# The queries' halves copied in exchanged order for the relative tiles, and two taps of every pooled unit on TensorE

## The edit

After the high half of a query group is made, ScalarE copies it into a second buffer with the image's rows and columns exchanged (`turn`), and the same for the low half (`turn_low`); twelve copies in all, six in each layer. Kind 0 then reads the exchanged copy with consecutive tokens. In layer 2 kind 1 comes first (`KINDS`). In layer 0 all nine units do two taps on TensorE instead of 2, 2, 2, 2, 1, 0, 0, 2, 2, and the sixteen relative tiles fall in units 4 and 5, eight in each, instead of 4, 6 and 6 in units 4 to 6. Buffers move to make room, and layer 2's projection weights are loaded behind the placements. Its core:

```diff
 PE_TAPS = 2
-PE_TAPS_OF_UNIT = (2, 2, 2, 2, 1, 0, 0, 2, 2)
+PE_TAPS_OF_UNIT = (2,) * 9
...
         q3, k3 = ([piece(kb_memory, 2 * i + a) for a in range(2)] for i in range(2))
+        wproj16 = wproj_memory[:, :].bitcast(F16)
+        turned = {0: [piece(values16, a) for a in range(2)], 2: [piece(stage16, 0), piece(wproj16, 0)]}
         q16 = {0: [piece(ka_memory, a, GH * TOK) for a in range(2)], 2: [piece(qfull16, a) for a in range(2)]}
...
         pads = [m.rearrange("p (r c) -> p r c", c=PAD)
-                for m in (wproj_memory[:, :], ka_memory[:, GH * TOK + 2 * CH * TOK:].bitcast(F32))]
+                for m in (wproj_memory[:, 0:PAD * PAD], ka_memory[:, GH * TOK + 2 * CH * TOK:].bitcast(F32))]
...
         rstd = probs[:, 1, 2:4, :].rearrange("p h n -> p (h n)")
-        pe_taps = [vbias[:, 0:PE_TAPS * P].rearrange("p (i n) -> p i n", n=P),
-                   taps_memory[:, 0, :, :], taps_memory[:, 1, :, :]]
+        pe_taps = [m.rearrange("p (i n) -> p i n", n=P)
+                   for m in (vbias[:, 0:PE_TAPS * P], wproj_memory[:, PAD * PAD:PAD * PAD + PE_TAPS * P],
+                             wproj_memory[:, PAD * PAD + PE_TAPS * P:])]
         pooled = vgroup[:, :, :].rearrange("p t n -> p (t n)")
...
-        REL_STEPS = {4: range(0, 4), 5: range(4, 10), 6: range(10, 16)}
+        REL_STEPS = {4: range(0, 8), 5: range(8, 16)}
         GAIN_AFTER_TAP, LOW_AFTER_TAP, REL_AFTER_TAP = 1, 5, 6
...
         REL_TILES = 2 * SIDE // 4
+        KINDS = {0: (0, 1), 2: (1, 0)}
+
+        def kind_and_index(l, m):
+
+            return KINDS[l][m // (SIDE // 4)], m % (SIDE // 4)
+
...
             def place_rel_high(l):
-                for kind in range(2):
-                    sp.wait_ge(L[l]["rel_hi"], (kind + 1) * SIDE // 4)
+                for n, kind in enumerate(KINDS[l]):
+                    sp.wait_ge(L[l]["rel_hi"], (n + 1) * SIDE // 4)
                     place_rel(sp, l, kind, 0)
...
             sp.wait_ge(L[0]["x_done"], CH * NHALF)
-            load_proj(2, 1)
             for n, (t, g) in enumerate(PLAIN_UNITS[2]):
...
                 place_high(2, t, g, n)
+            load_proj(2, 1)
             sp.wait_ge(L[2]["prep_read"], PREP_TILES[2])
...
                             pe.wait_ge(lay["table_lo"], 1)
-                            pe.wait_ge(lay["lo"], CH)
+                            pe.wait_ge(turned_ready, 2 * CH)
                         if n == rel_tiles(u)[0]:
...
-                kind, i = m // (SIDE // 4), m % (SIDE // 4)
+                kind, i = kind_and_index(l, m)
                 for p in range(4):
...
                     for a, b in PRODUCTS:
-                        q = q16[l][b].rearrange("p g (h w) -> p g h w", w=SIDE)
-                        q = q[:, :, :, pos] if kind == 0 else q[:, :, pos, :]
+                        source = q16[l][b] if kind else turned[l][b]
+                        q = source.rearrange("p g (i s) -> p g i s", s=SIDE)[:, :, pos, :]
                         last = mm(o, rel_tab[:, a, kind, GH * (SIDE - 1 - pos):GH * (2 * SIDE - 1 - pos)], q,
...
                     n = REL_AT[l] + m
+                    if kind_and_index(l, m) == (0, 0):
+                        pe.wait_ge(turned_ready, 4 * CH)
                     pe.wait_ge(lay["prep_read"], max(n - 5, NHALF * CH))
...
+            def turn(dst, src):
+
+                nc.scalar.activation(dst.rearrange("p (w h) -> p w h", h=SIDE),
+                                     src.rearrange("p (h w) -> p w h", w=SIDE), ACT.Copy)\
+                    .then_inc(turned_ready, 1)
+
+            def turn_low(l, g):
+
+                act.wait_ge(L[l]["lo"], g + 1)
+                turn(turned[l][1][:, g, :], q16[l][1][:, g, :])
+
             def pooled_qkv():
...
                             .then_inc(lay["vt_read"], 1)
+                    if 2 <= u < 2 + CH:
+                        turn_low(0, u - 2)
                     if 1 <= u <= units:
...
                         high(u - 1)
+                    if 1 <= u <= CH:
+                        turn(turned[0][0][:, u - 1, :], target(u - 1))
                     if u == CH - 1:
...
                     if l == 2 and n == CH:
+                        turn_low(2, CH - 1)
                         relative(l)
...
                     nc.scalar.activation(half_of(l, t, g, n, 0), kfull[g % 2], ACT.Copy).then_inc(lay["hi"], 1)
+                    if l == 2 and n < CH:
+                        turn(turned[2][0][:, g, :], kfull[g % 2])
+                        if n >= 1:
+                            turn_low(2, n - 1)
...
                         dve.wait_ge(lay["lo"], before[-1] + 1)
+                    if l == 2 and before and before[-1] < CH:
+                        dve.wait_ge(turned_ready, 2 * CH + (2 * before[-1] if before[-1] else 1))
                     for c in range(NHALF):
```

More of the change, by code:

```diff
@@ L100, in build @@
         arena = sb("arena", [P, CH * 3 * C + KT * P])
-        wproj_memory = sb("wproj", [P, PAD * PAD])
-        taps_memory = sb("taps_memory", [P, 2, PE_TAPS, P])
+        wproj_memory = sb("wproj", [P, PAD * PAD + 2 * PE_TAPS * P])
         qfull = sb("qfull", [P, CH, TOK])
@@ L267, in build @@
         prepared = sem("prepared")
-        rel_done = sem("rel_done")
+        turned_ready = sem("turned_ready")
         out_written = sem("out_written")
@@ L583, in place_rel_low @@
             def place_rel_low(l):
-                for kind in range(2):
-                    pool.wait_ge(L[l]["prep_read"], REL_AT[l] + (kind + 1) * SIDE // 4)
+                for n, kind in enumerate(KINDS[l]):
+                    pool.wait_ge(L[l]["prep_read"], REL_AT[l] + (n + 1) * SIDE // 4)
                     place_rel(pool, l, kind, 1)
```

## What the kernel has to compute

```python
# layer 0: x + L0(gn(x)); layer 2: the same without conv and layer_norm
q, k, v = (x @ w_qkv.T + b_qkv) split into 12 heads of 32
q = layer_norm(dwconv3x3(q, w_pool_q), g_q, b_q)    # k, v likewise
attn = einsum('bqc,bkc->bqk', q * scale, k)
rel_h = einsum('bhwc,hkc->bhwk', q as 32 x 32 image, Rh)   # for each row h a table of its own
rel_w = einsum('bhwc,wkc->bhwk', q as 32 x 32 image, Rw)   # for each column w a table of its own
attn = softmax(attn + rel_h[..., :, None] + rel_w[..., None, :])
o = attn @ v            # layer 0 adds q here
return o @ w_proj.T + b_proj
```

## Baseline

| what | value |
|---|---|
| median of three runs | 1024.31 us |
| the profiled execution's own time | 1025.19 us |
| its span in the profile | 1023.4 us |
| TensorE (PE) busy | 913.4 us (89%) |
| VectorE (DVE) busy | 637.0 us (62%) |
| ScalarE (ACT) busy | 444.9 us (43%) |
| GpSimd (POOL) busy | 505.6 us (49%) |
| mean granted TensorE clock | 0.938 |
| chain that ended last | PE 68%, DVE 18%, ACT 5%, POOL 4%, DMA 2% |

### Its profile

The page is one execution under the profiler, slowest core; times in us unless marked ns, Lnnn a source line. Parts: engine busy times, 40 slices in busy tenths (PEclk is TensorE's granted clock), DMA queues, the critical chain, the costliest instruction groups (busy, mean ns, idle before and its releaser), DMA issues.

```text
span 1023.4 us, 12967 instructions
## 1 busy us (share of the span) xinstructions
PE 913.4 (89%) x5362; PEld 354.5 (35%) x5362; DVE 637.0 (62%) x960; ACT 444.9 (43%) x454; POOL 505.6 (49%) x191
## 2 busy tenths in 40 slices
PE   3999887999999997997857899999996989999988
PEld 2344531333333235433533333333234332222223
DVE  4997888767666353226447867666345587777733
ACT  2365452455555520302220255555552516565561
POOL 0010111588999940000230189888970318888890
PEclk9999996899999996877988899999997989999999
DMA  6021453110000013000393000000002000000001
GB/s 216 1 62 32 68 87 85 42 43 12 12 11 2 12 47 111 1 0 0 93 145 72 8 1 12 7 7 12 12 1 93 1 1 1 12 9 8 9 12 62
DMA packets 28099, 36.32 MB, mean 35 GB/s; under 512 B 7620, under 2 KB 20732, under 8 KB 28040
## 3 DMA queue, kind: packets, MB, share of 16 engines
q1 hardware_dynamic: 25480, 29.20, 11.5%
q0 software_dynamic: 2560, 6.30, 3.6%
HBM read 14.79 MB, written 1.57 MB: 16 GB/s over the span
## 4 chain that ended last, share of the span: by engine, by line
PE 68%; DVE 18%; ACT 5%; POOL 4%; DMA 2%; SPq 2%; issue 1%; DVEq 0%; POOLq 0%; ACTq 0%
PE banks L622 68%; DVE negmax_half L1600 6%; DVE negmax_half L1624 4%; POOL probs L564 4%; DVE probs L1564 2%; DMA ka<-stage 1%; SPq L405 1%; DMA average<-in_average 1%; DVE stats L1760 1%; ACT ka L1350 1%; DVE xn_o L1494 1%; DVE arena L1546 0%; DVE x L1766 0%; ACT probs L1248 0%; DVE values L1489 0%
## 5 line engine op out<-in xcount | busy, mean ns | idle before, releaser
L1624 DVE TENSOR_REDUCE negmax_half<-banks 128x1 f32<-128x512 f32 x384 | 252.2, 688 | 118.1 <-PE banks L622 117.5
L564 POOL TENSOR_TENSOR probs<-probs,arena 128x2048 f32<-128x2048 f32 x52 | 236.1, 4539 | 111.7 <-ACT arena L1400 67.0
L622 PE MATMUL banks<-ka,qa 96*128 96x512 f16 x384 | 154.7, 406 | 23.0 <-DMA ka<-stage 15.0
L1600 DVE TENSOR_REDUCE negmax_half<-banks 128x1 f32<-128x512 f32 x192 | 119.5, 681 | 51.6 <-PE banks L622 51.4
L622 PE MATMUL banks<-qa,ka 97*128 97x512 f16 x384 | 147.9, 385 | 1.2 <-ACT probs L1400 1.2
L622 PE MATMUL banks<-qb,kb 128*128 128x512 f16 x384 | 146.9, 382 | 0.0
L1400 ACT ACTIVATE arena<-banks 128x1024 f32<-128x1024 f32 x100 | 101.7, 1024 | 77.4 <-PE banks L622 74.6
L564 POOL TENSOR_TENSOR probs<-probs,stage 128x2048 f32<-128x2048 f32 x26 | 118.4, 4555 | 11.3 <-ACT stage L1400 8.1
L622 PE MATMUL banks<-xn_o,arena 128*128 128x512 f16 x378 | 92.0, 402 | 15.0 <-DVE xn_o L1494 14.3
L622 PE MATMUL banks<-kb 32*128 32x512 f16 x768 | 85.2, 391 | 15.4 <-DVE negmax_half L1600 11.0
L622 PEld LDWEIGHTS banks<-qa,ka 97*128 97x128 f16 x384 | 37.6, 98 | 104.5 <-ACT arena L1400 31.0
(11 more groups left out here) (207 smaller groups left out, 1189.6 us busy)
## 6 DMA issues: line engine op xcount, KB each, us to landing
probs<-in_wqkv SPq DMA_DIRECT2D x6, 576.0 KB, 6.2
qa<-rinv SPq DMA_DIRECT2D x12, 256.0 KB
qa<-in_wqkv SPq DMA_DIRECT2D x3, 576.0 KB, 8.9
wproj<-in_wproj SPq DMA_DIRECT2D x3, 576.0 KB, 4.0
ka<-in_onehot SPq DMA_DIRECT2D x12, 130.0 KB
x<-in_x SPq DMA_DIRECT2D x3, 512.0 KB, 4.6
kb<-in_onehot SPq DMA_DIRECT2D x12, 128.0 KB
qb<-kb POOLq DMA_DIRECT2D x8, 192.0 KB, 9.0
```

Source lines behind the costliest of these rows:

```text
L564: nc.gpsimd.tensor_tensor(prob(l, b, 0), prob(l, b, 0), prob(l, b, t), ALU.add)\
L622: return nc.tensor.matmul(o, lhs, rhs, start=start, stop=stop, skip_group_check=True)
L1600: nc.vector.tensor_reduce(negmax_half[:, j * QT + tq, h:h + 1], banks[:, GH + j if b == 0 else 6 + n % 2, :], AX.X, ALU.max, negate=True). ...
L1624: nc.vector.tensor_reduce(negmax_half[:, n // 2, n % 2:n % 2 + 1], banks[:, bank_of_maximum(l, b, n), :], AX.X, ALU.max, negate=True).then ...
```

## On the chip

Change in run time: -1.2%.

The changed kernel took 1011.57 us, the median of four runs (1008.86 to 1015.02), beside 1024.32 us for the kernel before: a ratio of 0.9878 (95% interval 0.9847 to 0.9910), 12.75 us less. The profiled execution took 1008.86 us, the fastest of the four, with a span of 1007.0 us; before it was 1023.4 us.

What follows compares the result with a forecast made beforehand. TensorE was taken to bound both stretches where the change acts, through strided reads of kind 0's relative tiles. From 1024.3 us, 9 us in layer 2 and 7 us in layer 0 gave about 1008 us, range 1000 to 1017.

Steps and rivals of the forecast that it cites:

- 9 in layer 2: Layer 2: the relative-tile stage of 20 us should end near 506 to 507; 9 us saved, the 11.3 less the copies.
- 7 in layer 0: Layer 0: TensorE nets -5.4 us, VectorE -6.4 us and no longer sits behind strided tiles; 7 us expected.
- The step that explained layer 2: Layer 2's relative tiles become bound by two evictions of about 0.5 us per tile rather than by TensorE; 9 us saved.
- the wait for transfers would shift without growing: Layer 2: relative rows, then keys, go to placement sooner with as many bytes, so the 13.66 us wait shifts, not grows.
- TensorE's 11.3 us less the copies: Each stage: 96 strided matmuls save 0.118 us each, some 11.3 us off TensorE; layer 2 keeps 9 us after the copies.
- The speed of the copied tiles: Kind 0's relative tiles in both layers: strided matmuls take 167 ns each, contiguously read ones 49 ns; 96 per stage.
- The price of the copies: Twelve ScalarE copies of about 1.06 us each, the mean of the like copy, most falling where ScalarE idles.
- had charged 1 to 2 us: In each stage, one or two ScalarE copies that the tiles now wait for, 1 to 2 us.
- TensorE's net as -5.4 us: Layer 0: TensorE loses 11.3 us of strided reads and takes ten matmuls of 592 ns (5.9 us), net -5.4 us.
- VectorE's as -6.4 us: Layer 0: VectorE gives up five taps of 1.28 us, 6.4 us.
- The rival that it named: Layer 2 transfers start no sooner; layer 0 copies (6.4 us) and taps (5.9 us) on chain: about 1030 us; slower, chance 0.03.

## Afterwards

### Why the prediction was right, and which of its steps failed

The forecast of 1008 us in a range of 1000 to 1017 us held the measured 1011.6 us, and the direction was right. Its sum of 16 us (9 in layer 2, 7 in layer 0) was 3 us too large. The step that explained layer 2 failed: it gave the whole gain to the faster reads and nothing to the exchanged order.

**The main cause.** The gain comes from three parts: the exchanged order of the two kinds of relative tiles in layer 2, the copies that let kind 0 (the tiles of image columns) read consecutive tokens, and the taps on TensorE in layer 0. The order alone took the kernel from 1024.3 to 1018.5 us. On top of it neither the copies with the old taps (1019.8 us) nor the taps without the copies (1022.3 us with two steps of relative tiles, 1023.3 us with three) gave anything more, and both together gave 1011.6 us. The copies and the taps with the old order took 1020.2 us. In the profiled executions 7.5 us come from layer 2, in the stretch from its normalised input to the landing of its first keys, and 4.1 us from layer 0, from the first tap to the first maximum. In layer 2 it is mostly the order: with the order alone, strided reads kept, the stretch fell from 62.4 to 56.2 us; with the copies and the old order it stayed at 62.2 us; with both it was 54.9 us. In layer 0 it is the copies and the taps together: with the copies but the old taps the stretch took 127.2 us, with the taps but no copies 127.6 to 128.1 us, with both 122.9 us, before 127.0 us.

**Layer 2: the step that failed.** The prediction said that a shorter TensorE stage would send relative rows and keys to their placement sooner, and that the wait for transfers would shift without growing. It counted TensorE's 11.3 us less the copies. But before, the transfers ran nearly back to back from the first relative placement until the keys had landed, for 28.9 us, and in the changed kernel for 30.4 us. The windows from the first placement to the issue of the keys and from there to their landing show it, of before, then of the changed kernel (the last two columns are the DMA share, which adds up the time of all packets and can pass 1, and GB/s):

```profile
512.70:522.01 9.31, 9.31 (x111) 6.10 (x109) 6.14 (x11) 4.97 (x9) 4.51 (x8) 1.00 0.92 139
522.01:541.58 19.57, 4.59 (x23) 1.92 (x21) 4.51 (x5) 1.06 (x1) 3.96 (x8) 0.71 1.08 170
```

```profile
494.63:505.61 10.98, 10.98 (x105) 8.78 (x104) 6.28 (x12) 3.93 (x8) 4.52 (x8) 1.00 0.92 135
505.61:525.06 19.45, 6.47 (x31) 2.78 (x30) 5.23 (x6) 2.11 (x2) 3.97 (x8) 0.81 1.08 165
```

So in both the time at which the *first* kind was ready set the end. Before, that was the slow kind, first placed 33.5 us into the stretch. With kind 1, which never read by stride, in front it was 23.1 us even without copies, and the keys landed 6.2 us sooner though they were issued no sooner. It was not the full 10.4 us, because the strided second kind was placed only 38.8 us into the stretch: the transfers had run dry for 3.8 us (DMA share 0.04), and 33.1 us passed from the first placement to the landing. The copies closed that gap: the second kind was placed after 32.1 us, and it was 30.4 us to the landing. The first placement came 1.4 us later than with the order alone, so that 1.3 us were left as their gain, though the keys were issued 6.7 us sooner still, after 37.4 instead of 44.1 us. The prediction was within 1.5 us of layer 2's gain, and that was luck: it named a cause that gave 0.2 us when tried with the old order, where the wait for the copies ate what the faster reads gave, and it left out the cause that gave 6.2 us alone.

**The speed of the copied tiles was mis-sized.** The forecast took kind 0 to fall from 167 ns a matmul to the 49 ns of kind 1. It fell to about 82 ns, so 96 matmuls gave back some 8 us, not 11.3 us. What was left is the write: kind 0 still writes every fourth element of PSUM, and when it was made to write contiguously the median matmul fell from 286 to 206 ns. The Trainium skill, page "SBUF — State Buffer", section "Door 1: The DMA port swizzle", says that an SBUF access that crosses to a new 16-byte line each time pays a penalty, and that a PSUM access pattern that isn't contiguous significantly slows matmuls. These runs agree with both parts: 344 ns a matmul with a strided read and write, 286 ns with the write alone strided, 206 ns with neither.

**The price of the copies was mis-sized.** The forecast priced them at 1.06 us each, from a copy in order. With a read at a stride of 32 elements they took 1.9 to 2.0 us, and in layer 2 the last of them ended at 491.6 us, 4 us after the first tile had started (487.5 us), so ScalarE began to evict that much late; the forecast had charged 1 to 2 us. ScalarE's timeline of the changed kernel, the last two copies and the first evictions:

```profile
487.83 3.75 ACT L1239 ACTIVATE wproj<-qfull 128x1024 f16<-128x1024 f16 x2
491.47 3.13 ACT L1403 ACTIVATE values<-banks 128x384 f16<-128x384 f32 x8
```

**Layer 0: right that both engines had to be relieved, too large in size.** It counted TensorE's net as -5.4 us and VectorE's as -6.4 us, and expected 7 us. VectorE's busy time in units 4 to 6 (of the nine pooled units; these hold the relative tiles) did fall by 6.1 us, but TensorE's only by 2.7 us (48.42 to 45.75), since the tiles gave less than counted. The stretch from unit 4 to unit 7 fell by 6.1 us; units 3 and 7 gave 2.3 us back (12.5 against 11.5 us, and 11.1 against 9.8 us), which the forecast had not counted. Unit 3 took 12.5 us in every kernel with the copies and 11.5 us in every one without; unit 7 took 11.1 us only where all taps and the two steps of eight tiles came together, and 9.8 us elsewhere.

**The rival that it named** (transfers that start no sooner in layer 2, copies and taps on the chain in layer 0, 1030 us) did not come, but each half of it showed in a kernel with a part of the change: with the old order the first placement came 32.9 us into the stretch against 33.5 us before, and without the copies the added taps filled TensorE (53.37 us busy of 54.47 us in units 4 to 6).

What stays open: how the remaining difference between the two profiled spans, 4.8 us in parts where the program does the same work, splits into chance and consequence. Over the traces the part between the two stretches lay between 318.4 and 324.3 us, the changed kernel's own being the shortest. The first tap came after 28.7 to 29.3 us in the four kernels with all taps and two steps and after 30.0 to 30.7 us in the other four; why was not tried.

### What to carry to other kernels

Where a run of transfers behind a stage is the bound, ask which product starts it: putting the cheap half first cost no instruction and gave 6.2 us in that layer, and making the dear half twice as fast gave 1.3 us on top, with the copies that this needs. Where two engines take turns as the bound, relieving one alone can show nothing (127.2 us and 127.6 to 128.1 us against 127.0 us in layer 0, and 122.9 us with both), so neither part can be judged by itself. A stride has a price at each end it is moved to (matmul read, PSUM write, copy, eviction): price each from a row of that very access.

### What was not expected of the hardware

When kind 0 was made to write PSUM contiguously and its evictions to write the stride instead, the strided fp16 write cost far more than the strided PSUM write that it replaced: evictions of 128x384 took 2.12 us instead of 0.49 us on ScalarE and 1.84 us instead of 0.56 us on VectorE, where the PSUM stride had cost a tile of twelve matmuls some 0.4 us, an estimate from 82 against 49 ns a matmul. That kernel took 1023.5 us. A copy of 128x1024 with a strided read cost the same whether its source was fp32 (2.0 us) or fp16 (1.9 to 2.0 us), beside 1.06 us for a copy in order. And the granted clock moved 3 us about in a part that is the same in both kernels: the experts' two long TensorE pieces took 28.98 and 35.12 us in the trace of before, at a mean granted clock of 0.72 and 0.81, and 27.31 and 33.73 us in that of the changed kernel, at 0.76 and 0.85.
